# Lists of tokens by expert: products of comparison tables in PSUM in place of indirect stores

## The edit

Each row number `dest` is split on VectorE into a row in its tile (the low seven bits) and a tile (the rest). For four tiles of tokens at a time and both choices (eight parts in all), VectorE compares the row with 0..127 and the tile with 0..71, and multiplies the second table by the token's number. TensorE multiplies the two tables, 64 products that accumulate in one PSUM bank, so that the bank holds for each row of each tile the number of its token. One copy takes it to `got`. The parts are made two at a time in the first four kept tiles, ahead of the gating on VectorE and ahead of the next tile's transposes on TensorE. The table of the tiles' experts moves behind the copy. The DRAM table, its clearing, the stores and the loads are gone.

```diff
+LIST_PART = 4
+LIST_PARTS = NT // LIST_PART
...
-        zero = sb("zero", [P, LIST_ROWS // P], U32)
-        put_at = sb("put_at", [P, TOPK, 2 * RING], U32)
-        put = sb("put", [P, 2 * RING], U32)
-        got = sb("got", [P, RING], U32)
+        row_i = sb("row_i", [P, P], U32)
+        row = sb("row", [P, P])
+        token_f = sb("token_f", [P, NT])
+        list_row_i = sb("list_row_i", [P, TOPK, NT], U32)
+        list_tile_i = sb("list_tile_i", [P, TOPK, NT], U32)
+        list_row = sb("list_row", [P, TOPK, NT])
+        list_tile = sb("list_tile", [P, TOPK, NT])
+        row_hot = yg[:].rearrange("p n c d -> p n (c d)").rearrange("p n (c i s) -> p n c i s", c=TOPK, i=LIST_PART)
+        tile_hot = [a[:].rearrange("p (c i) s -> p c i s", c=TOPK)
+                    for a in (past, sb("tile_hot", [P, TOPK * LIST_PART, MOE_TILES]))]
+        got = sb("got", [P, MOE_TILES], U32)
...
-        ps = [ctx.enter_context(nc.psum_tensor(f"moe_ps{i}", [P, 512], F32)) for i in range(7)]
-        x_ps, h_ps, u_ps, g_ps, y_ps, route_ps, count_ps = ps
+        ps = [ctx.enter_context(nc.psum_tensor(f"moe_ps{i}", [P, 512], F32)) for i in range(8)]
+        x_ps, h_ps, u_ps, g_ps, y_ps, route_ps, count_ps, list_ps = ps
...
-            for half in range(2):
-                sp.wait_ge(put_done[half], 16 * TOPK * NT // 2)
-
-            def load_got(r, first, last):
-                for i in range(RING):
-                    at = snap(sp, (r * RING + i) * P)
-                    if not first:
-
-                        sp.wait_ge(gathered[i], 16 * r)
-                    sp.dma_start(got[:, i:i + 1], t["lists"][bass.ds(at, P), :]).then_inc(got_loaded[i], 16)
-
-            rings(sp, MOE_TILES, load_got)
...
-            then(pool.memset(zero[:], 0))
-            pool.dma_start(t["lists"].rearrange("(p n) a -> p (n a)", p=P), zero[:]).then_inc(table_cleared, 16)
...
+            then(pool.iota(row_i[:], pattern=[[1, P]], base=0, channel_multiplier=0))
             assert steps == CONSTANTS
 
 
             pool.wait_ge(dest_made, 1)
-            pool.wait_ge(table_cleared, 16)
-
-            def put_tokens(r, first, last):
-                for half in range(2):
-                    slots = range(half * RING, (half + 1) * RING)
-                    if not first:
-
-                        pool.wait_ge(put_done[half], 16 * TOPK * RING * r)
-                    lo, hi = slots[0], slots[-1] + 1
-                    pool.tensor_copy(put[:, lo:hi], token[:, bass.ds(r * 2 * RING + lo, RING)]).then_inc(put_copied, 1)
-                    pool.tensor_copy(put_at[:, :, lo:hi], dest[:, :, bass.ds(r * 2 * RING + lo, RING)]).then_inc(put_copied, 1)
-                    pool.wait_ge(put_copied, 2 * (2 * r + half + 1))
-                    pool.sem_inc(put_ready, 1)
-                    for i in slots:
-                        for c in range(TOPK):
-                            pool.indirect_dma_start(t["lists"], bass.IndirectOffsetOnAxis(ap=put_at[:, c, i:i + 1], axis=0),
-                                                    put[:, i:i + 1], None).then_inc(put_done[half], 16)
-
-            rings(pool, NT // 2, put_tokens)
-
-            def gather(r, first, last):
-                for i in range(RING):
-
-                    if not first:
-                        pool.wait_ge(x_turned, KEPT + RING * (r - 1) + i + 1)
-                    elif i < KEPT_RING:
-                        pool.wait_ge(y_made, max(range(i, KEPT, KEPT_RING)) + 1)
-                    else:
-                        pool.wait_ge(r_turned, KEPT - RING + i + 1)
-                    pool.wait_ge(got_loaded[i], 16 * (r + 1))
-                    pool.sem_inc(gather_ready, 1)
-                    pool.indirect_dma_start(xg[:, i], None, t["x1"],
-                                            bass.IndirectOffsetOnAxis(ap=got[:, i:i + 1], axis=0)).then_inc(gathered[i], 16)
-
-            rings(pool, MOE_TILES, gather)
+            pool.wait_ge(list_made, 1)
+            for q in range(MOE_TILES):
+                i, r = q % RING, q // RING
+                if r > 0:
+                    pool.wait_ge(x_turned, KEPT + RING * (r - 1) + i + 1)
+                elif i < KEPT_RING:
+                    pool.wait_ge(y_made, max(range(i, KEPT, KEPT_RING)) + 1)
+                else:
+                    pool.wait_ge(r_turned, KEPT - RING + i + 1)
+                pool.indirect_dma_start(xg[:, i], None, t["x1"],
+                                        bass.IndirectOffsetOnAxis(ap=got[:, q:q + 1], axis=0)).then_inc(gathered[i], 16)
...
+            def list_tokens(m):
+
+                pe.wait_ge(tile_hot_made, m + 1)
+                for c in range(TOPK):
+                    for i in range(LIST_PART):
+                        first, last = m == c == i == 0, m == LIST_PARTS - 1 and c == TOPK - 1 and i == LIST_PART - 1
+                        add = pe.matmul(list_ps[:, 0:MOE_TILES], row_hot[:, m % 2, c, i], tile_hot[m % 2][:, c, i], start=first, stop=last)
+                add.then_inc(listed, 1)
+
             pe.wait_ge(shared_loaded, 2 * 16)
             turn_x(0, 0, kept_loaded[0], 16)
             for g in range(KEPT):
                 up(g, E, g == 0)
+                for m in range(2 * g, min(2 * g + 2, LIST_PARTS)):
+                    list_tokens(m)
                 if g + 1 < KEPT:
                     turn_x(g + 1, (g + 1) % KEPT_RING, kept_loaded[(g + 1) % KEPT_RING], 16 * ((g + 1) // KEPT_RING + 1))
...
+            then(dve.tensor_copy(row[:], row_i[:]))
+            then(dve.tensor_copy(token_f[:], token[:]))
...
             dve.tensor_copy(dest[:], dest_f[:]).then_inc(dest_made, 1)
-
-            for e in range(E):
-                then(dve.tensor_scalar(past[:, e], slot[:], ends[:, e:e + 1], None, ALU.is_ge))
-            then(dve.tensor_reduce(owner[:], past[:].rearrange("p e s -> p s e"), mybir.AxisListType.X, ALU.add))
-            then(dve.tensor_scalar(owner[:], owner[:], float(E - 1), None, ALU.min))
-            dve.tensor_copy(expert[:], owner[:]).then_inc(rows_made, 1)
+            dve.wait_ge(dest_made, 1)
+            then(dve.tensor_scalar(list_row_i[:], dest[:], P - 1, None, ALU.bitwise_and))
+            then(dve.tensor_scalar(list_tile_i[:], dest[:], P.bit_length() - 1, None, ALU.logical_shift_right))
+            then(dve.tensor_copy(list_row[:], list_row_i[:]))
+            then(dve.tensor_copy(list_tile[:], list_tile_i[:]))
+
+            def tiles_of(m):
+
+                own = slice(LIST_PART * m, LIST_PART * (m + 1))
+                each = [P, TOPK, LIST_PART, MOE_TILES]
+                hot_tile = tile_hot[m % 2]
+                if m >= 2:
+                    dve.wait_ge(listed, m - 1)
+                rows = [P, TOPK, LIST_PART, P]
+                dve.tensor_tensor(row_hot[:, m % 2], list_row[:, :, own].unsqueeze(3).to_broadcast(rows),
+                                  row[:].unsqueeze(1).unsqueeze(1).to_broadcast(rows), ALU.is_equal)
+                dve.tensor_tensor(hot_tile, list_tile[:, :, own].unsqueeze(3).to_broadcast(each),
+                                  slot[:].unsqueeze(1).unsqueeze(1).to_broadcast(each), ALU.is_equal).then_inc(tile_hot_step, 1)
+                dve.wait_ge(tile_hot_step, m + 1)
+                dve.tensor_tensor(hot_tile, hot_tile, token_f[:, own].unsqueeze(1).unsqueeze(3).to_broadcast(each),
+                                  ALU.mult).then_inc(tile_hot_made, 1)
+
+            def owners():
+
+                for e in range(E):
+                    then(dve.tensor_scalar(past[:, e], slot[:], ends[:, e:e + 1], None, ALU.is_ge))
+                then(dve.tensor_reduce(owner[:], past[:].rearrange("p e s -> p s e"), mybir.AxisListType.X, ALU.add))
+                then(dve.tensor_scalar(owner[:], owner[:], float(E - 1), None, ALU.min))
+                dve.tensor_copy(expert[:], owner[:]).then_inc(rows_made, 1)
...
             for g in range(KEPT):
+                for m in range(2 * g, min(2 * g + 2, LIST_PARTS)):
+                    tiles_of(m)
                 gate_u(g, g == 0)
                 if g > 0:
                     add_kept(g - 1)
                 copy_g(g, g == 0)
+                if 2 * g == LIST_PARTS:
+                    dve.wait_ge(listed, LIST_PARTS)
+                    dve.tensor_copy(got[:], list_ps[:, 0:MOE_TILES]).then_inc(list_made, 1)
+                    owners()
```

More of the change, by code:

```diff
@@ L1081, in moe @@
         both_made, counted, dest_made, rows_made = sem("both_made"), sem("counted"), sem("dest_made"), sem("rows_made")
-        table_cleared, put_copied, put_done = sem("table_cleared"), sem("put_copied"), sems("put_done", 2)
-        got_loaded, gathered, x_loaded = sems("got_loaded"), sems("gathered"), sems("x_in")
+        tile_hot_step, tile_hot_made, listed, list_made = (
+            sem(n) for n in ("tile_hot_step", "tile_hot_made", "listed", "list_made"))
+        gathered, x_loaded = sems("gathered"), sems("x_in")
         x_turned, x_copied, upped, h_made, g_made, g_turned, g_copied, downed = (
```

(3 more changed lines are left out.)

## The computation

```python
scores = jax.nn.sigmoid(xt @ gate_w.T)
top_scores, top_idx = jax.lax.top_k(scores, TOP_K)
top_scores = top_scores / (jnp.sum(top_scores, axis=-1, keepdims=True) + 1e-20)
top_scores = top_scores * ROUTED_SCALE
combine = jnp.sum(jax.nn.one_hot(top_idx, E, dtype=xt.dtype) * top_scores[..., None], axis=1)
h = jnp.einsum('td,edh->eth', xt, w1)
u = jnp.einsum('td,edh->eth', xt, w3)
y = jnp.einsum('eth,ehd->etd', jax.nn.silu(h) * u, w2)
routed = jnp.einsum('etd,te->td', y, combine)
shared = jax.nn.silu(xt @ sw1) * (xt @ sw3) @ sw2
return (routed + shared).reshape(b, s, d)
```

## Where the time went without the edit

| what | value |
|---|---|
| median of 3 executions | 3140.72 us (3138.34 to 3146.89) |
| profiled execution, its own time | 3149.62 us |
| profiled execution, its span | 3147.9 us |
| TensorE busy (matmul) | 2455.8 us, 78% |
| VectorE busy | 2030.3 us, 64% |
| GpSimd busy | 2071.8 us, 66% |
| kept tiles: first matmuls of the shared expert | at 2239.54 us |
| routed tiles: first matmuls of an expert | at 2380.10 us |
| two successive routed tiles' matmuls start | at 2405.99 and 2414.08 us |
| 64 stores of token numbers, median from issue to landing | 13.2 us |

### Profiler output for the unedited kernel

One profiled execution on the slowest core, in us unless ns is written; L12 is line 12 of the kernel. 1 busy time (PEld: TensorE's weight loads), 2 busy tenths in 40 slices (PEclk: granted clock), 3 DMA queues, 4 the chain that ended last, 5 costly groups with the idle time before them and its releaser, 6 DMA issues. The chain is left out here.

```text
span 3147.9 us, 36738 instructions
## 1 busy us (share of the span) xinstructions
PE 2455.8 (78%) x9730; PEld 1466.8 (47%) x9731; DVE 2030.3 (64%) x2482; ACT 1737.1 (55%) x2717; POOL 2071.8 (66%) x888
## 2 busy tenths in 40 slices
PE   6679778887986987888798789757658999999600
PEld 2445444554554545455455445544424565566300
DVE  2789988788888888889788887987401111111255
ACT  4877777786777678678677767753101112211111
POOL 0988997897888789779878978994351111111154
PEclk9789889988998998999899899867879999999855
DMA  3544545455454545545454554452692222222265
GB/s 114 165 149 165 169 165 165 148 171 181 157 164 164 157 155 174 166 156 171 155 167 160 163 177 145 161 174 74 199 141 69 63 67 67 63 63 67 87 197 177
DMA packets 201583, 447.81 MB, mean 142 GB/s; under 512 B 34272, under 2 KB 34400, under 8 KB 200104
## 3 DMA queue, kind: packets, MB, share of 16 engines
q1 hardware_dynamic: 168848, 374.23, 38.1%
q0 software_dynamic: 12960, 35.73, 4.1%
q10 hardware_dynamic: 19584, 35.66, 3.1%
HBM read 400.80 MB, written 44.73 MB: 142 GB/s over the span
## 5 line engine op out<-in xcount | busy, mean ns | idle before, releaser
L956 DVE TENSOR_TENSOR_SCAN v<-ps,v 128x512 f32<-128x512 f32 x1024 | 1199.3, 1209 | 154.8 <-ACT ps L660 136.9
L460 POOL TENSOR_TENSOR v<-du,b_bc 128x2048 f32<-128x2048 f32 x256 | 1161.1, 4539 | 168.4 <-PE ps L841 165.6
L660 ACT ACTIVATE ps<-delta,a_neg 128x512 f32<-128x512 f32 x1024 | 691.9, 687 | 363.8 <-DVE v L956 353.7
L841 PE MATMUL ps<-ident,v 128*128 128x128 f32 x4096 | 575.1, 291 | 116.2 <-POOL v L468 101.7
L794 PE MATMUL ps<-xn_t,w_in 128*128 128x512 f32 x1024 | 532.7, 670 | 165.0 <-DVE u L916 104.2
L841 PEld LDWEIGHTS ps<-ident,v 128*128 128x128 f32 x4096 | 512.6, 151 | 271.9 <-issue 142.6
L964 DVE TENSOR_TENSOR v<-v,ps 128x1024 f32<-128x1024 f32 x352 | 421.9, 1199 | 26.5 <-ACT ps L668 26.4
L468 POOL TENSOR_TENSOR v<-v,c_bc 128x1024 f32<-128x1024 f32 x160 | 377.4, 2359 | 80.7 <-DVE v L956 80.4
L794 PEld LDWEIGHTS ps<-xn_t,w_in 128*128 128x128 f32 x1024 | 209.6, 215 | 415.0 <-issue 320.0
L1332 PE MATMUL moe_ps<-w,xt 128*128 (+1 forms) x1280 | 398.7, 465 | 1.8 <-ACT xt L1416 1.5
L1235 POOL DMA_INDIRECT xg<-x_dram,got x72 | 68.6, 953 | 497.4 <-PE moe_ps L1323 459.8
(11 more groups left out here) (164 smaller groups left out, 2496.5 us busy)
## 6 DMA issues: line engine op xcount, KB each, us to landing
b_bc<-bc_rows_dram SPq DMA_DIRECT2D x256, 512.0 KB, 4.4
c_bc<-bc_rows_dram SPq DMA_DIRECT2D x512, 256.0 KB, 3.6
w_in<-w_in_dram SPq DMA_DIRECT2D x128, 256.0 KB, 3.0
y_rows_dram<-y ACTq DMA_DIRECT2D x72, 256.0 KB, 2.0
w<-w_dram SPq DMA_DIRECT2D x9, 1408.0 KB, 18.2
out_dram<-y ACTq DMA_DIRECT2D x40, 256.0 KB, 2.3
w_f<-w_f_dram SPq DMA_DIRECT2D x36, 256.0 KB, 4.1
x_in<-x_dram SPq DMA_DIRECT2D x8, 1024.0 KB, 6.7
```

What stands on the lines that cost most here:

```text
L460: pool.tensor_tensor(v[:, k % RING_V], du[:, GW * g:GW * (g + 1)].unsqueeze(2).to_broadcast(each), b_bc[:, k % RING_BC].unsqueeze(1).to_br ...
L660: act.activation(da_ps[s % RING_DA][:], delta[:, blk], ACT.Exp, scale=a_neg[:, blk, state:state + 1]).then_inc(da_made, 1)
L841: return pe.matmul(y_ps[tt // 2][:, (tt % 2 * GW + j) * P:(tt % 2 * GW + j + 1) * P], src[:, tt * P:(tt + 1) * P], ident[:], is_transpose= ...
L956: dve.tensor_tensor_scan(h, da_ps[s % RING_DA][:], h, 0.0, ALU.mult, ALU.add).then_inc(scanned, 1)
```

## Expected

Without the stores, TensorE and VectorE should bound the kept-tile stage instead of DMA: 4.5 + 33 + 32 + 4 = 74 us in place of 127, a gain of 53, giving 3088 us, range 3074 to 3110.

## Timing with the edit

New time over old: 0.9869, so faster.

| | before | after |
|---|---|---|
| median time | 3140.7 us | 3099.14 us (3096.76 to 3107.91) |
| ratio to before | 1 | 0.9869, 95% interval 0.9849 to 0.989 |
| profiled span | 3147.9 us | 3099.6 us |
| first kept tile's matmuls to first routed tile's | 140.56 us | 95.80 us |
| second kept tile's matmuls to first routed tile's (seven tiles) | 127.06 us | 75.34 us |

The change makes the kernel 41.6 us faster by the medians. The two profiled spans differ by 48.3 us, and 44.8 of these lie between the first kept tile and the first routed tile: the routed tiles still follow each other every 8.08 us, and the stages before and after differ by 1 to 3 us.

A forecast was written before the change was run, and what follows sets the result against it.

The forecast's parts named there:

- the stores' traffic: Kept-tile stage: the 64 small stores clog the DMA engines, 0.95 busy at 138 GB/s; without them weights should arrive in time.
- bound by TensorE and VectorE: Kept-tile stage without the stores: these two engines, no longer DMA, set the pace; seven tiles take 74 us, not 127.
- The first tile's delay: First kept tile: list work stands ahead of the gating, so the second tile starts some 4.5 us later.
- The 64 products: TensorE in the kept tiles: 64 added matmuls at about 0.27 us each at most, 17 us.
- VectorE's price: VectorE in the kept tiles: eight parts, each a comparison of 1.20 us and two operations of 0.7; 5.2 a tile.
- The next three tiles: Kept tiles after the first: the two lists partly hide, for a period of about 11 us, 33 us together.
- The last four tiles and the drain: End of the kept-tile stage: four tiles at 8.1 us, 32 together, then 4 for drain, gather and copy.
- A remark that the first routed tiles might spend less time at the low clock: First routed tiles: they start with TensorE busy, so perhaps less low clock; the first took 7.49 us before.
- The way to a slower kernel: Kept-tile stage: weights and tiles clog DMA themselves, 127 us stays, added work costs about 25: 3166 us; slower 0.02.

## Looking back

### Why the prediction was right, and where its sum missed

**What held: the stores' traffic was the cause.** The prediction read the old kernel's 64 small stores of token numbers as what clogs the DMA engines, so that the weights and the tiles' loads come late and TensorE waits; without them the stage should become bound by TensorE and VectorE. The end of the stores' traffic is the main cause of the gain. With only the 64 stores put back into the new kernel, nobody reading them or waiting for them before the kernel's end, it took 3141.01 us, as long as the old one (ratio 0.9993, 0.998 to 1.0005; the exact match is partly chance, as that kernel also makes the new list and waits for no stored one), and the weights of one expert again took 17.8 us to land instead of 6.7. The stretch from the second of the eight kept tiles (those of the shared expert) to the first routed tile fell from 127.06 to 75.34 us with the change, and rose to 113.96 with the stores back. Taking away only the list's loads and the wait for it in the old kernel gained 9 us (ratio 0.9971). That TensorE and VectorE would then set the pace held for TensorE alone: from 2268 to 2326 us it is busy without a gap, and it waits for no table there.

The order of the loop makes a slow load so dear: from the fourth on, a kept tile's load starts only when an earlier tile's result is there, so little time is left to hide it. In the old kernel TensorE waited 43.7 us for these loads; in the new one, where they land in 3.4 us, it doesn't wait. The waits cost more than their length. With the stores put back the seven tiles took 38.6 us more, 30.5 of it waiting and most of the rest work behind the waits: six products that take 2.74 us at full clock took 3.84 to 4.61 there, and in one such stretch the granted clock was 0.60.

The Trainium skill, "DMA: Bandwidth & Descriptors", Rules for kernel authors, says that DMAs issued from several engines all run on the same 16 DMA engines and interleave. The trace agrees: GpSimd's stores slowed SyncE's loads, 22 MB taking 1735 engine-microseconds beside them and 893 without.

**The balance of the measured gain.** The new kernel without its list building, the gathers reading constant token numbers, took 3082.44 us (ratio 0.9804). So the stores and the wait for the list had cost about 62 us (0.0196 of 3142.6). Of these, 9 us were the wait for the list, and by difference the other 53 the stores' traffic; this takes the two to add, which no run shows. Building the list by tables and products gives about 20 us back (0.0065, with some 12 to 29 inside the intervals), which leaves the measured 42.

**What missed: three terms of the sum.** The prediction counted 4.5 us for a later second tile, 33 for the next three, 32 for the last four and 4 for the drain: 74 us in place of 127, a gain of 53. The profile shows 82.3 us, a gain of 44.8, and the medians a gain of 41.6; the time, 3099.14 us against 3088 forecast, lay inside the range of 3074 to 3110.

- *The first tile's delay: 6.96 us, not 4.5.* The 64 products had been priced at about 0.27 us each at most. TensorE waited 5.12 us for the first table, and behind that wait the granted clock was 0.50 from 2249 to 2256, the lower of its two levels (1.2 and 2.4 GHz). The first two sets of eight products took 3.69 and 3.62 us, 0.46 us a product; later ones, at full clock, 1.90, or 0.24. The 16 products so took 3 us more than priced. VectorE's price held: 2.6 us for a part was forecast, and 2.61 measured.
- *The next three tiles: 36.6 us, not 33.* They took 13.41, 11.60 and 11.61. The prediction let the tables and the products partly hide. The tables did, but TensorE had no gap in which its 16 products could: they came in full on top of a tile's 8.08 us. That each tile was only 0.6 above the 11 assumed is partly luck, as the 16 added 3.5 us where their price would have made 4.3. The first of the three tiles also began at the low clock: the shared expert's first matmuls took 6.70 us instead of 4.90.
- *The last four tiles and the drain: 38.7 us, not 36.* Three periods were 8.08 as forecast. From the last kept tile's matmuls to the first routed tile's it took 14.48 us where 12.1 had been allowed. The first gather waits for the seventh kept tile's result, goes out at 2327.65 and takes 3.64 us to land, and the transposes and the copy follow.

A remark that the first routed tiles might spend less time at the low clock came to 0.9 us for the first tile: 6.58 us instead of 7.49.

**The way to a slower kernel.** The prediction's strongest counter-case was that weights and tiles clog the DMA engines by themselves, so that the stage keeps its 127 us and the new work comes on top. It fell: without the stores the transfers run at 212 to 267 GB/s with engines 0.55 to 0.70 busy. Its price had a slip too: it set VectorE's tables at 42 us, but eight parts of 2.6 us are 21, and 2.61 us a part is what the trace shows.

### What to carry to other kernels

Price a burst of tiny stores by what it does to the large loads beside it, and less by its own queue: compare the GB/s and the landing time of the loads before and during the burst. To tell contention from waiting, put the traffic back without its reader, and take the reader's wait away with the traffic left in. Work that replaces the transfers counts in full where it comes ahead of a ready engine's next step, here about 20 us of 62. Matmuls behind a wait may run at the low clock, as here, and should be priced so.

### What the runs showed of the hardware

- The queue's share doesn't show who does the harm. The stores' queue had 2.7% of the engines' time, yet the loads' packets took nearly twice their time beside it, and the DMA engines read as 0.95 busy while moving 138 GB/s, against 374 to 379 GB/s at 0.91 to 0.93 with no stores.
- The Trainium skill, "DMA: Bandwidth & Descriptors", Specifications, asks for at least 512 B per transfer for full rate. The stores here wrote 4 bytes per element, and with the loads beside them the DMA engines moved 138 GB/s. The runs show that such stores slow large loads on another queue, but not by which mechanism.
- GpSimd issued a plain store of 128 numbers every 0.53 us (64 in 34.15) and an indirect one in 0.96 us, with 0.30 us of idle time before the next.
